# A row maximum as the guard of the head norms, and the cosine multiplication ahead of the row maxima

### Which function is being tuned?

```python
x = x + 0.5 * ffn(layernorm(x))      # two layers
x = x + attn(layernorm(x))
x = x + 0.5 * ffn(layernorm(x))      # two layers, the same weights
```

```python
h = shift_token(x)
q, k, v = split(h @ wqkv)                       # per head
q = q / clip(norm(q), 1e-12) * qs
k = k / clip(norm(k), 1e-12) * ksc
q = q * cos * scale + rotate_half(q) * sin * scale
k = k * cos / scale + rotate_half(k) * sin / scale
o = local_attention(q, k, v)                    # masked softmax(8 q k^T) v
x = x + o @ wo
h = layernorm(shift_token(x)) * lg + lb
a, g = split(h @ w1 + b1)
x = x + (a * gelu(g)) @ w2 + b2
```

### What does the change do?

The guard (a maximum with 1e-24) was a `tensor_scalar` on the 16 sums of squares; it becomes a `reduce_max` along the innermost axis of an array of 16 pairs, (sum, 1e-24), whose second column is set once at the start. In `step` the cosine multiplication (`rotate`) moves from behind the row maxima to ahead of them, and the residual of t4 stands directly behind the row maxima in every step, where before it did so only with j = 3.

```diff
+        sums = sb("sums", [128, 16, 2])
...
             def sum_squares(t):
                 n = num(t)
                 dve.wait_ge(sq_done, n + 1)
-                V.reduce_sum(nrm[:, 0, :], sq.rearrange("p (g d) -> p g d", d=DH), AX).then_inc(ss_done, 1)
+                V.reduce_sum(sums[:, :, 0:1], sq.rearrange("p (g d) -> p g d", d=DH), AX).then_inc(ss_done, 1)
                 dve.wait_ge(ss_done, n + 1)
                 if not isinstance(t[1], int) or n:
                     dve.wait_ge(lnq_done, n)
-                V.tensor_scalar(nrm[:, 1, :], nrm[:, 0, :], 1e-24, None, ALU.max).then_inc(ssc_done, 1)
+                V.reduce_max(nrm[:, 1, :], sums[:, :, :], AX).then_inc(ssc_done, 1)
...
+                if t1 is not None:
+                    rotate(t1)
                 if t2 is not None:
                     row_max(t2, 0)
                     row_max(t2, 1)
-                if mlp_due:
+                if t4 is not None:
                     residual(t4)
-                if t1 is not None:
-                    rotate(t1)
                 if t3 is not None:
                     pt_evict(t3)
                 if mlp_due:
                     mlp_copy(t4)
                 if t1 is not None:
                     rotated_rest(t1)
-                if t4 is not None and not mlp_due:
-                    residual(t4)
                 if t2 is not None:
                     reciprocal(t2)
...
             V.memset(cc[:, 0:1], 1e-5)
+            V.memset(sums[:, :, 1:2], 1e-24)
```

### What does the profiler show before the change?

How to read it: one execution, slowest core, us unless ns; L and a number is a source line. 1 busy time by engine, 2 the same in 40 slices (tenths; PEclk the granted TensorE clock), 3 DMA queues, 4 the chain that set the end, 5 groups by cost and what they waited for, 6 DMA issues and landing times. The chain is left out here.

```text
span 1088.8 us, 23352 instructions
## 1 busy us (share of the span) xinstructions
PE 947.2 (87%) x8135; PEld 643.3 (59%) x8135; DVE 822.3 (76%) x1365; ACT 675.2 (62%) x1839; POOL 468.9 (43%) x483
## 2 busy tenths in 40 slices
PE   6678999989999997788989977889999998999975
PEld 3566667676766765334545534676766767676652
DVE  4788878797888975586777825887887979788752
ACT  3457776667777665335655554667777666777743
POOL 3456345553734433032342243573645435374510
PEclk8889999999999998869999988899999999999998
DMA  7000110010001002010202010010001001000110
GB/s 223 22 20 22 24 24 19 19 31 21 21 20 29 19 19 72 26 59 32 89 2 90 3 59 10 21 30 20 19 19 29 21 21 31 20 19 19 29 30 20
DMA packets 30475, 36.03 MB, mean 33 GB/s; under 512 B 5527, under 2 KB 21191, under 8 KB 30407
## 3 DMA queue, kind: packets, MB, share of 16 engines
q1 hardware_dynamic: 28935, 34.62, 12.1%
q10 hardware_dynamic: 1152, 0.52, 0.2%
q0 software_dynamic: 320, 0.01, 0.0%
HBM read 7.68 MB, written 1.05 MB: 8 GB/s over the span
## 5 line engine op out<-in xcount | busy, mean ns | idle before, releaser
L1055 ACT ACTIVATE arena<-PS,arena 128x128 f32<-128x128 f32 x512 | 179.8, 377 | 143.8 <-DVE arena L1338 143.8
L1692 POOL TENSOR_TENSOR arena<-arena,sinT 128x512 f32<-128x512 f32 x128 | 179.0, 1419 | 183.7 <-DVE arena L1295 183.7
L1711 POOL TENSOR_TENSOR arena<-arena 128x1024 f32<-128x1024 f32 x64 | 121.8, 1904 | 77.3 <-DVE arena L1346 77.3
L622 PE MATMUL PS<-arena 128*64 128x128 f32 x1024 | 128.6, 280 | 18.4 <-DVE arena L1330 17.3
L622 PEld LDWEIGHTS PS<-arena 128*64 128x64 f32 x1024 | 114.1, 140 | 48.5 <-issue 44.2
L624 PE MATMUL PS<-arena 128*64 128x128 f32 x1024 | 129.8, 282 | 0.0
L1705 POOL TENSOR_TENSOR arena<-arena 128x256 f32<-128x256 f32 x64 | 63.4, 991 | 151.2 <-DVE arena L1309 148.4
L624 PEld LDWEIGHTS PS<-arena 128*64 128x64 f32 x1024 | 114.1, 140 | 0.0
L1055 ACT ACTIVATION_READ_ACCUMULATOR arena<-PS,arena 128x1 f32 x512 | 110.5, 216 | 0.0
L599 PE MATMUL PS<-C,arena 128*128 128x128 f32 x512 | 70.3, 282 | 34.4 <-POOL arena L1705 21.7
L580 PE MATMUL PS<-wqkv_s,h_in 128*128 128x512 f32 x192 | 89.8, 468 | 11.8 <-DVE h_in L1277 8.1
(11 more groups left out here) (154 smaller groups left out, 2094.9 us busy)
## 6 DMA issues: line engine op xcount, KB each, us to landing
arena<-arena SPq DMA_DIRECT2D x128, 128.0 KB, 2.3
arena<-nsq SPq DMA_DIRECT2D x72, 128.0 KB
arena<-in_L_ffn_wqkv_dram SPq DMA_DIRECT2D x4, 768.0 KB, 5.7
out_dram<-arena SPq DMA_DIRECT2D x4, 256.0 KB, 2.8
arena<-constants_dram SPq DMA_DIRECT2D x1, 768.0 KB, 6.9
arena<-arena SPq DMA_DIRECT2D x48, 4.0 KB, 1.7
w_s<-in_L_ffn_w_dram SPq DMA_DIRECT2D x1, 682.0 KB, 8.5
arena<-in_L_attn_x_dram ACTq DMA_DIRECT2D x8, 64.0 KB, 3.3
```

Source lines behind the costliest of these rows:

```text
L622: mm(o[0:64].rearrange("p (a c) -> p a c", a=2), qz[:, h, 0:64], split, start=False, stop=h % 4 == 3)
L1055: last = A(p_s[:, k, h, :], sc_ps[:, h * 128:(h + 1) * 128], ACT.Exp, bias=nmax[:, k, h:h + 1], accum_out=den[:, k, h:h + 1])
L1692: last = P.tensor_tensor(rs[:, 512 * c:512 * c + 512].rearrange("p (h a d) -> p h a d", h=HEADS, a=2), swapped, sinT[:, L % 2, j, c, :].re ...
L1711: P.tensor_tensor(p_s[:, k, :, :], p_s[:, k, :, :], rden[:, k, :].rearrange("p (h o) -> p h o", o=1).broadcast_to((128, HEADS, 128)), ALU. ...
```

### How long did it take before?

| | |
|---|---|
| time, median of 3 | 1094.06 us (1086.57 to 1094.88) |
| time of the profiled execution | 1090.64 us |
| its span in the profile | 1088.8 us |
| PE busy | 947.2 us (87%) |
| DVE busy | 822.3 us (76%) |
| ACT busy | 675.2 us (62%) |
| POOL busy | 468.9 us (43%) |

### Faster or slower?

Slower: a run takes 1.4% more time than it did.

The kernel after took 1109.48 us (median of 4, 1104.32 to 1112.70) beside 1090.32 us for the kernel before on the same chip: ratio 1.0145, 95% interval 1.0096 to 1.0194. A second measurement on another chip gave 1108.86 us beside 1090.38 us, ratio 1.0173 (1.0133 to 1.0213). Each ratio is given with its own interval and is not simply the quotient of the two medians, which is 1.0176 in the first case. The span in the profile grew from 1088.8 to 1106.8 us.

The account below looks back on a forecast made before the run. The prediction took the local-attention blocks to be bound by a ring of VectorE, GpSimd, TensorE and ScalarE, with VectorE's order deciding. Middle steps minus 10, opening plus 12, closing about zero: plus 2 us, 1096 us, range 1080 to 1114.

Parts of the forecast that it names:

- the sum's main terms: Over the program: minus 10 us in the middle steps and plus 12 us in the opening steps, giving plus 2 us.
- Opening steps: First step of a batch: row maxima 1.22 us later, guard returns 0.3; plus 0.9 us over some 14 steps, plus 12 us.
- Middle steps: Middle steps of a batch: 0.3 us less per step with the cheaper guard, over about 32 steps, minus 10 us.
- ScalarE's slack: Middle steps: ScalarE's spare time nearly takes up the softmax starting 1.2 us later.
- Closing steps: Last step of a batch: about zero change.
- The guard, forecast 0.2 us each: VectorE: about 0.2 us instead of 576 ns, 64 times; up to 24 us of work goes, counted only where the ring of engines sees it.
- The multiplication gets in ahead of the sines: Middle steps: cosine multiplication takes 1.22 us instead of 2.28, sines end about 1 us later, transposes stay where they are.
- The named way to a slower end: Middle steps: GpSimd first, multiplication 2.3 us ahead of row maxima, 0.7 us more per step, 1118 us; no separate chance.

### Why the time stayed in the range but not where it was expected

The forecast was 1096 us, +2 us on the 1094.06 us of before, most likely within 1%; the range of 1080 to 1114 us holds the measured 1109.48 us, and a loss over 1% had been given 0.32. As a change it was +19.2 us (from 1090.32 us), near the upper end of the +20 that the range allowed: the range held by its width and not by the sum, and both of the sum's main terms erred the same way.

The main cause of the loss is the opening step of each batch (j = 0), where VectorE comes late from the MLP of the batch before and the softmax waits for its row maxima. A cosine multiplication of 1.22 us ahead of them delays all that follows. The trace has +16.0 us of the span's +18.0 there (+14.6 in a second profile); the old order in these steps alone took the kernel from 1108.86 to 1094.58 us on one chip; and that one move alone, put into the kernel before, cost 1.77% (1.05 to 2.49).

Point by point:

- **Opening steps, forecast +12 us, measured +16.0 us.** The mechanism was right (row maxima 1.22 us later, softmax, squares and sums later by as much), the term too small: 1.12 us in a regular step, not 0.9. The forecast had the cheaper guard return 0.3 us. It returns nothing there: with the new guard alone the 14 opening steps summed to 216.37 us against 216.36. The normalisation also needs ScalarE's root, which stands behind the evictions of the transposes: in one opening step of the kernel before the guard ended at 853.36 us and the root began at 853.65, in the kernel after at 867.47 and 868.02. And the transposes start behind the eviction that follows the softmax, 0.29 us after its end before and 0.25 us after, so it is by this way, and not by the sums, that the delay reaches the normalisation.
- **Middle steps, forecast -10 us, measured +2.5 us. This is the step that failed.** The forecast counted a gain for all 32 middle steps from one in which the multiplication takes 2.28 us. In the kernel before it took so long (2.06 to 2.35 us) in 14 of them, and with the new guard alone, where only one still does, the 32 steps got 5.1 us shorter, not 10. The forecast also took it that a later softmax would be covered by ScalarE's slack and that the transposes would stay where they are. It left out that the transposes of q and k write the buffer which ScalarE's eviction of the transposed probabilities must first leave, and that this eviction stands behind the softmax. In a middle step of the kernel after, the eviction ends 6.51 us after the start of the normalisation and the transposes start at 6.76; with the new guard alone it is 5.26 and 6.49. That step takes 9.95 us (9.71 with the new guard alone, 10.09 in a step of before with the long multiplication). GpSimd's part of the rotation, behind the delayed sines, ends within 0.01 us of the eviction there, so a second chain is as long, and that the eviction alone took the gain back is read from the trace and not shown by an experiment. The sum of the middle steps is 323.4 to 324.2 us in all five profiles with the new order in them, 321.8 us before.
- **Closing steps, forecast about zero, measured +0.1 us.** Right.
- **The guard, forecast 0.2 us each and up to 24 us of VectorE's work.** Measured 0.187 us and 24.9 us less work (36.8 to 11.9 us), none of which showed in the time: with the new guard alone the ratio was 1.0007 (0.9981 to 1.0034).
- **The multiplication gets in ahead of the sines, takes 1.22 us, and the sines end about 1 us later.** Right: 1.23 us instead of 2.28, and 3.57 us instead of 2.50. The Trainium skill, page "SBUF — State Buffer", section "Who interferes with whom", says that VectorE and GpSimd share a port pair, that a VectorE instruction with two SBUF inputs contends with a GpSimd instruction that reads SBUF, and that issue order decides who blocks; the trace agrees, 1.05 us off the one and 1.07 us onto the other.
- **The named way to a slower end, GpSimd first and 2.3 us ahead of the row maxima, 1118 us.** It happened in 2 of the 64 instances (2.25 and 2.23 us); the mean is 1.256 us. Its 1118 us lay outside the forecast's own range.

That GpSimd's longer sines (1419 to 1659 ns on average) are not the main cause of the loss was shown twice: the kernel with the opening steps wholly in the old order keeps them at 1661 ns and yet gives 14.3 us back, and the kernel before with the new guard alone has its shortest middle steps, 9.71 us, with sines of 3.50 us.

### What carries over to other kernels?

Where one order of instructions serves steps of several kinds, cost a move in each kind by itself: find the step in which the engine arrives late and another engine already waits for it, because there an instruction put ahead counts almost in full (here 1.12 of 1.22 us a step), and work taken off that engine elsewhere (here 34.8 us) does not pay for it. Before slack is called slack, follow every consumer of the delayed work, buffers that must come free included. An instruction that is long only because it stands waiting for another engine can be made short by another order as well as by a cheaper form (here 195 and 187 ns, from 576).

### What did the runs show of the hardware?

- The old guard on 16 numbers per partition took 0.17 us alone, 0.26 to 1.24 us where it overlapped GpSimd's multiplication of the probabilities (0.89 in one middle step of the kernel before), and 1.38 to 1.44 us beside a GpSimd memset. In the new order, with the old guard, it met neither as a rule and averaged 195 ns instead of 576: the order alone took away nearly all that the new guard takes away. The Trainium skill, page "SBUF — State Buffer", section "Who interferes with whom", counts `tensor_scalar` among the instructions that can take the shared pair, and says that a `tensor_reduce` on this chip never contends; the traces agree: the row maximum in its place took 185 to 189 ns in all 64 instances, and with the new guard alone 46 of the 64 overlapped that multiplication of GpSimd's.
- The kernel before has two kinds of middle steps, about 9.7 to 10.0 us and about 10.1 us, with the same program. In the long kind the multiplication starts just behind GpSimd's second sine instruction and takes 2.3 us; in the short kind it gets in between the two and takes 1.2 to 1.3 us, and the sines take 3.5 to 3.6 us. Small shifts choose: where the multiplication started within 0.02 us of the second sine instruction, both outcomes occur. With only the opening steps made longer, the untouched middle steps became 3.3 us shorter in sum.
- The stretch between the blocks, whose instructions the change does not touch, took 271.7 to 277.0 us over these profiles, and with the new guard alone it was the longest. What sets it stays open. Of the 7.4 us that this kernel's steps had won, 4.2 us went there and 2.2 us into the stretch behind the last normalisation, which over the eight profiles was the longer the lower TensorE's mean granted clock (as a share of full speed) was in it: 58.55 us at 0.88 before, 60.72 at 0.84 with the new guard alone, 61.98 at 0.82 with the multiplication moved in the opening steps alone.
